# Last batch's router logits from folded weights, a listed end order, and a two-factor scaling on GpSimd

## The chip, the cores and the metric

One Trainium2 chip, one of its cores. The metric is the device time of one launch in microseconds, the median of several runs. Engines are named as the profile names them: PE (TensorE), DVE (VectorE), ACT (ScalarE), POOL (GpSimd), SP (the queue that issues most DMAs).

## What is computed

Eight batches of 112 rows of 256 numbers pass through two cross-attention layers, each with a residual feed-forward part. All in float32. Cut to what matters here, the end of it:

```python
x = x + tanh(g_xattn[1]) * L1_xattn(layernorm(x), ctx, ..., Wo, bo)   # attn_out @ Wo + bo
x = x + tanh(g_ffn[1]) * L1_ffn(layernorm(x), gate_w, gate_up_proj, down_proj)

def L1_ffn(x):                       # 8 experts, 2 per row
    probs = softmax(x @ gate_w.T)
    w, idx = top_k(probs, 2); w = w / sum(w)
    return sum over experts e: combine[:, e] * (silu(x @ g_e.T) * (x @ u_e.T)) @ dn_e.T
```

So the choice of experts for a row needs the row after the second attention's output projection `Wo`, its residual, and a layer norm (mean and variance over 256 columns).

## The kernel before

The kernel is one hand-scheduled program. `attention_order()` makes one list of stages for both attention layers: each stage of each batch gets a due time, the list is sorted by it, and every engine walks the same list and issues what of a stage is its own. A stage is ordered on an engine by its place in the list and across engines by semaphores. `expert_order()` is a second list for the experts.

First layer (stages `kp`, `spk`, `S0`, `max0`, `st`, `ex`, `V0`, `wo`): per batch, keys and queries are normed on the way. `kss` (DVE) sums squares, POOL takes the power -1/2 (line 1961), `ksc` (DVE, line 1207) scales, and `spk` (PE, line 603) transposes the result. `S0` are scores of four heads, `max0` (DVE) their maxima, `st` and `V0` the transposed scores and the values.

Second layer: batches 8 to 15 of the list (batch b is `n = 8 + b`), four pairs of heads each. `S` are scores (PE) with maximum (DVE) and exponential (ACT, with row sums), `sc` the scaling of the exponentials by 1/sum on POOL (line 2023; 56 operations, the last batch is scaled elsewhere), `T` transposes (PE, line 767) and copies by ACT and DVE, `V` the values, `aT` a copy, `wo` the output projection (PE, line 833), `res` the residual (DVE, lines 1305 and 1311).

Then the router of each batch: `stats` (DVE statistics, then an addition and a power on POOL, lines 1948 and 1950), `norm` (DVE, line 1179, rows minus mean times `rstd`), `xt` (two transposes on PE, line 561), `xtc` (ACT copies out of PSUM, and a copy of the normed rows), `rt0` (two matmuls with the gate weights `GW`, line 852), `rt1` (DVE maximum and index of the logits; ACT exponential), `rt2` (DVE one-hot rows `hot`, `chosen`), `rt3` (DVE gates), `rt4` (PE counts of rows per expert, line 862), `rt5` (DVE positions, lines 1466 to 1475; POOL then scatters the batch's rows by two indirect DMAs, line 2033). The last scatter of the last batch opens the experts: rows come back by DMA, `xin` transposes them (line 888).

Matmul results of these stages go to three PSUM banks (5, 6, 7) that a loop at the top of `build` hands out: a stage named in `BANK_USERS` takes the bank that the list empties first, and waits (`take`) until the stage named by `emptied_by` has released it. `WARM` names stages ahead of which `keep_warm` issues dummy transposes on PE (line 532): 18 ahead of `xt` of batch 7, 26 ahead of its `rt4`, 62 ahead of the first `xin`. `split` and `low` split expert 0's weights into two parts, on ACT and DVE.

Of the kernel before, what the change touches and what calls it, by code (L numbers as in the profile page):

```python
# [6 lines left out]
F = mybir.dt.float32  # L7
# [62 lines left out]
def f_(ap):  # L70
# [13 lines left out]
              "rt0", "rt4", "rb")  # L84


def emptied_by(stage, *i):
# [4 lines left out]
    if stage in ("kp", "v"):  # L92
# [62 lines left out]
        (12.99, 'stats', 3), (15.67, 'norm', 3), (12.71, 'xt', 3), (32.66, 'xtc', 3), (54.61, 'rt0'), (36.67, 'rt1'),  # L155
        (39.15, 'rt2'), (61.25, 'rt3'), (65.88, 'rt4'), (67.25, 'rt5'))
# [16 lines left out]
WARM = {("kp", 0, 1, 0): 36, ("spk", 0, 2): 24, ("xt", NB - 1, 3): 18, ("rt4", NB - 1): 26, ("xin", 0): 62,  # L173
# [5 lines left out]
def attention_order():  # L179
# [45 lines left out]
    for _, _, entry in sorted(timed):  # L225
        order.put(*entry)
# [60 lines left out]
def build(nc, A, out):  # L287
    ctx = ExitStack()
    with ctx:
# [31 lines left out]
        B = overlay(30720,  # L321
# [3 lines left out]
                     ("QA1", 448, F), ("QB1", 448, F), ("V01", 1536, F), ("CS1", 1504, FR), ("_5", 272, F), ("WO", 1024, F)],  # L325
# [25 lines left out]
        WO = tile("WO", 128, 4, 256)  # L351
# [12 lines left out]
        GW = sb("GW", [128, 2, NE])  # L364
        bias = sb("bias", [NQ, 3, D])

        PF = sb("P", [128, 5120])
        P = PF[0:NQ, 0:2048].rearrange("p (a b) -> p a b", a=4)
# [177 lines left out]
        def tensor_attention(e, w):  # L546
# [6 lines left out]
            for stage, *i in order.entries:  # L553
# [262 lines left out]
                elif stage == "wo":  # L816
# [18 lines left out]
                    t.then_inc(s("wo"), 1)  # L835
                elif stage == "f2":
# [226 lines left out]
        def tensor_small(e, w, x):  # L1063
# [34 lines left out]
            w.wait_ge(s("fold"), 1)  # L1098
# [26 lines left out]
        def vector_attention(e, w):  # L1125
            for stage, *i in order.entries:
# [172 lines left out]
                elif stage == "res":  # L1299
# [5 lines left out]
                    e.tensor_tensor(tt[:, b % 2, :], ps[0:NQ, bank(*src), 0:256], bias[:, bi, :],  # L1305
                                    ALU.add).then_inc(bank_sem(*src), 1)
                    if r != 2:
                        w.wait_ge(s("act0"), 2)
                        for sem_, v in emptied(src):
                            w.wait_ge(sem_, v)  # L1310
                        e.scalar_tensor_tensor(X[:, b, :], tt[:, b % 2, :], tg[0:NQ, gi:gi + 1], X[:, b, :],
                                               ALU.mult, ALU.add).then_inc(s("radd"), 1)
                elif stage == "radd":
# [113 lines left out]
        def vector_route(e, w, stage, b):  # L1427
# [4 lines left out]
            if stage == "rt1":  # L1432
# [5 lines left out]
            elif stage == "rt2":  # L1438

                for sem_, v in emptied(("rt0", b)):  # L1440
                    w.wait_ge(sem_, v)
# [35 lines left out]
        def vector_experts(e, w):  # L1477
# [10 lines left out]
            e.tensor_reduce(fold[:, :], ident[:, :].rearrange("p (g t) -> p t g", g=4), AX.X, ALU.add).then_inc(s("fold"), 1)  # L1488
# [113 lines left out]
        def scalar_attention(e, w):  # L1602
            for stage, *i in order.entries:
                if stage == "xtc":
                    b, r = i
                    w.wait_ge(s("xt"), o_("xt", b, r))
# [152 lines left out]
                elif stage == "S":  # L1759
                    p = pair(*i)  # L1760
                    if p >= 2:
                        w.wait_ge(s("tr"), 2 * p - 2)
                    elif p == 1:
                        w.wait_ge(s("av0"), NQUAD)
# [519 lines left out]
```

## Time and profile before

| | us |
|---|---|
| median of 3 runs (lowest to highest) | 576.65 (576.62 to 577.17) |
| the profiled execution | 575.9 |
| its span, first to last instruction | 574.1 |
| PE busy, sum of its instructions | 549.1 |
| POOL busy | 270.7 |
| DVE busy | 395.3 |

The page divides the span's busy time by engine and line; windows give the same for a stretch; the chain of waits follows the work that ended last backwards, from what released each step. A line such as `405.38 2.89 PE ps L532 x26` says that from 405.38 us on, 2.89 us of that chain were 26 instructions of line 532 on PE that write `ps` (PSUM). In a row of the timeline the two numbers are start and length, and brackets give the engine's idle time just before and what ended it.

### The profile page before, as it was taken

To read this page: it belongs to the slowest core of one execution; us is meant where nothing else is said; L and a number is where in the kernel's file an instruction comes from. 1 tells how busy PE (TensorE), PEld (TensorE's weight loads), DVE (VectorE), ACT (ScalarE), POOL (GpSimd) and SP (SyncE) were. 2 spreads that over 40 slices of the span, in tenths; PEclk is the share of its full clock that TensorE was granted. 3 is DMA by queue.
4 is the path that set the end of the run, shared out by engine and by line. 5 is a ranking of instruction groups with operands and counts; after the bars stand their busy time and mean duration, and the time that the engine had idled before them with its cause. 6 is when DMAs were issued, how large, how long until landed. Compare 5 with 4: busy or idle time off the path is not lost.

```text
span 574.1 us, 13540 instructions
## 1 busy us (share of the span) xinstructions
PE 549.1 (96%) x5538; PEld 473.2 (82%) x5538; DVE 395.3 (69%) x757; ACT 319.0 (56%) x630; POOL 270.7 (47%) x237
## 2 busy tenths in 40 slices
PE   8999999999989999999999999999899998999994
PEld 8776767777757888988898898878799996999994
DVE  7887467687788667768656756757476774677752
ACT  3454545655656566556756555566356574566631
POOL 2568548658650156647756654641311333142432
PEclk9999999999999999999999999999999999999998
DMA  8910660000000000000000000009381577177111
GB/s 257 361 52 2 276 243 3 1 3 1 3 2 1 1 2 1 10 1 25 18 9 18 9 25 2 25 2 389 121 269 56 212 258 242 23 253 261 18 13 24
DMA packets 22556, 50.14 MB, mean 87 GB/s; under 512 B 6304, under 2 KB 15568, under 8 KB 19152
## 3 DMA queue, kind: packets, MB, share of 16 engines
q1 hardware_dynamic: 17792, 44.42, 21.2%
q0 software_dynamic: 3456, 3.69, 3.5%
q10 hardware_dynamic: 1232, 1.01, 0.6%
q8 instruction: 49, 0.80, 0.6%
q14 instruction: 27, 0.22, 0.1%
HBM read 37.10 MB, written 12.52 MB: 86 GB/s over the span
## 4 chain that ended last, share of the span: by engine, by line
PE 74%; POOL 13%; DVE 7%; issue 3%; ACT 2%; DMA 1%; POOLq 0%; DVEq 0%
PE ps L65 15%; PE ps L66 14%; PE ps L67 14%; POOL sr L1961 6%; PE ps L767 4%; PE ps L785 4%; PE ps L755 4%; POOL P L2023 3%; PE ps L624 3%; DVE KN L1217 3%; PE ps L642 3%; PE ps L532 2%; PE ps L658 2%; PE ps L603 2%; POOL xs L2033 1%
## 5 line engine op out<-in xcount | busy, mean ns | idle before, releaser
L2023 POOL TENSOR_SCALAR P<-P,rinv 112x487 f32<-112x487 f32 x56 | 88.6, 1595 | 45.8 <-DVE rinv L1260 44.9
L65 PE MATMUL ps<-XGf,WH 128*128 128x256 f32 x252 | 71.4, 283 | 0.0
L66 PE MATMUL ps<-XGf,WH 128*128 128x256 f32 x252 | 71.3, 283 | 0.0
L67 PE MATMUL ps<-XGf,WL 128*128 128x256 f32 x252 | 71.3, 283 | 0.0
L1961 POOL TENSOR_TENSOR sr<-sv,mhalf 125x32 f32<-125x32 f32 x13 | 70.6, 5434 | 1.1
L1217 DVE TENSOR_REDUCE KN<-ps 112x4 f32<-112x1500 f32 x32 | 55.0, 1720 | 19.0 <-PE ps L624 18.8
L1585 DVE TENSOR_TENSOR WL<-WR,WH 128x1024 fp32r<-128x1024 f32 x48 | 57.2, 1220 | 12.7 <-ACT WH L1918 8.5
L437 POOL DMA_INDIRECT out<-WS,rows_i x16 | 28.7, 1792 | 63.4 <-ACT WS L1852 47.5
L1769 ACT ACTIVATE P<-ps,nm 112x487 f32<-112x487 f32 x64 | 41.9, 663 | 25.3 <-DVE nm L1252 25.3
L1706 ACT ACTIVATE P<-ps 125x1344 f32<-125x1344 f32 x32 | 41.4, 1293 | 21.4 <-PE ps L642 20.9
L1918 ACT ACTIVATE WH<-WR 128x1024 fp32r<-128x1024 f32 x48 | 48.7, 1050 | 0.1
L65 PEld LDWEIGHTS ps<-XGf,WH 128*128 128x128 f32 x252 | 48.4, 192 | 0.4 <-issue 0.4
L66 PEld LDWEIGHTS ps<-XGf,WH 128*128 128x128 f32 x252 | 48.4, 192 | 0.0
L67 PEld LDWEIGHTS ps<-XGf,WL 128*128 128x128 f32 x252 | 48.4, 192 | 0.0
L65 PE MATMUL ps<-HTf,CS 128*125 128x256 f32 (+1 forms) x120 | 44.5, 371 | 0.0
L1511 DVE TENSOR_TENSOR P<-P,ps 128x512 f32<-128x512 f32 x32 | 22.0, 687 | 32.4 <-PE ps L67 32.4
L1252 DVE TENSOR_REDUCE nm<-ps 112x1 f32<-112x487 f32 x64 | 38.2, 656 | 4.0 <-PE ps L755 3.9
L1837 ACT ACTIVATE P<-ps 128x512 f32<-128x512 f32 x32 | 19.0, 594 | 38.7 <-PE ps L67 36.6
L67 PE MATMUL ps<-HTf,CS 128*125 128x256 f32 (+1 forms) x120 | 39.1, 326 | 0.0
L65 PE MATMUL ps<-WH,HTf 128*128 128x256 f32 x128 | 36.9, 289 | 0.0
L66 PE MATMUL ps<-WL,HTf 128*128 128x256 f32 x128 | 36.2, 283 | 0.0
L67 PE MATMUL ps<-WH,HTf 128*128 128x256 f32 x128 | 36.2, 283 | 0.0
(280 smaller groups left out, 1510.4 us busy)
## 6 DMA issues: line engine op xcount, KB each, us to landing
WR<-in_gupT SPq DMA_DIRECT2D x16, 1024.0 KB, 7.7
WR<-in_dwnT SPq DMA_DIRECT2D x8, 1024.0 KB, 10.5
xs<-ZT SPq DMA_DIRECT2D x14, 516.0 KB, 6.0
CT<-in_ctxT SPq DMA_DIRECT2D x1, 2250.0 KB, 10.0
P<-xs SPq DMA_DIRECT2D x7, 256.0 KB, 10.4
Wk<-in_L_xattn_Wk SPq DMA_DIRECT2D x2, 512.0 KB, 11.1
Wv<-in_L_xattn_Wv SPq DMA_DIRECT2D x2, 512.0 KB, 11.5
out<-X SPq DMA_DIRECT2D x8, 112.0 KB, 1.9
```

The lines of the kernel that those rows point to most:

```text
L65: e.matmul(out, ah, bh, start=start, stop=False)
L66: e.matmul(out, ah, bl, start=False, stop=False)
L67: return e.matmul(out, al, bh, start=False, stop=stop)
L437: return e.indirect_dma_start(result, rows, src, None, bounds_check=NT - 1, oob_is_err=False, compute_op=ALU.add)
L1217: e.tensor_reduce(heads(KN[b % 2][0:NQ, 3, :])[:, 4 * k:4 * k + 4, 16], ps[0:NQ, 0:4, 0:NC], AX.X, ALU.max, negate=True).then_inc(s("smax" ...
L1252: e.tensor_reduce(nm[:, k:k + 1], ps[0:NQ, scores_bank(*i) + z, 0:487], AX.X, ALU.max, negate=True).then_inc(s("nm"), 1)
L1585: e.tensor_tensor(WL[x % 3][:, cs], WR[x % 3][:, cs], f_(WH[x % 2][:, cs]), ALU.subtract).then_inc(s("wl"), 1)
L1706: e.activation(PQ[:, q % 3, :].rearrange("p (g n) -> p g n", g=4), ps[0:125, 0:4, 0:3 * NQ], ACT.Exp).then_inc(s("ex"), 1)
L1769: e.activation(P[:, k, 0:487], ps[0:NQ, scores_bank(*i) + z, 0:487], ACT.Exp, bias=nm[:, k:k + 1], accum_out=rsum[:, k:k + 1] if i[0] < LA ...
L1918: e.activation(WH[x % 2][:, cs], WR[x % 3][:, cs], ACT.Copy).then_inc(s("wh"), 1)
L1961: e.tensor_tensor(sr[:, p, :], sv[:, p, :], mhalf[0:125, 0:32], ALU.pow).then_inc(s("sr"), 1)
L2023: e.tensor_scalar(P[:, k, 0:487], P[:, k, 0:487], rinv[:, k:k + 1], None, ALU.mult).then_inc(s("psc"), 1)
```

## The change

Three parts.

First, the last batch's expert choice. A layer norm followed by `GW` gives the same order of experts as the un-normed row times column-centred gate weights `GC`, since mean and positive scale drop out. So `rg`/`rgc` make `GC` (gate weights minus their column mean), `rw`/`rwc` multiply the transposed output weights `WoT` with `GC` and put the result as 8 further columns beside `WO`, and `rp`/`rpc` make the part `left` that comes from the row before the projection and from the bias `bo`. The last `wo` then has 264 columns, `res` of batch 7 adds one operation that forms `logit`, and `rt1` of batch 7 reads `logit`; ACT's exponential takes `rstd` as its scale. `xt` and `rt0` of batch 7 and the copy of `xtc` out of PSUM go; its copy of the normed rows stays. `WoT` and `bo` are two more loads. The three new matmul stages use the three banks.

Second, the end of the list is no longer sorted by due time but written out in `ENDING`. For batch 7, `rt1` and `rt2` now come before `norm`, `rt3` comes after `rt5`, and `rt5` of batch 6 directly after `stats` of batch 7; `rt4` of batch 6 follows `wo` on PE. The dummies are 14 ahead of the last `rt4`, none where `xt` was.

Third, the scaling on POOL has a second factor, 1.0.

```diff
+ENDING = (("v1", 7, 3), ("T", 15, 0), ("S", 15, 2), ("wo", 14), ("res", 6, 3), ("v1c", 7, 3), ("T", 15, 1),
+          ("S", 15, 3), ("stats", 6, 3), ("T", 15, 2), ("V", 15, 0), ("split", 0, 0), ("rv", 15), ("V", 15, 1),
+          ("norm", 6, 3), ("T", 15, 3), ("low", 0, 0), ("rb", 15), ("rbc", 15), ("V", 15, 2), ("xt", 6, 3),
+          ("xtc", 6, 3), ("V", 15, 3), ("aT", 15), ("rt0", 6), ("rt1", 6), ("rt2", 6), ("rt3", 6), ("split", 0, 1),
+          ("split", 0, 2), ("split", 0, 3), ("split", 0, 4), ("wo", 15), ("rt4", 6), ("res", 7, 3), ("stats", 7, 3),
+          ("rt5", 6), ("rt1", 7), ("rt2", 7), ("rt4", 7), ("norm", 7, 3), ("xtc", 7, 3), ("rt5", 7), ("rt3", 7),
+          ("split", 0, 5))
...
-WARM = {("kp", 0, 1, 0): 36, ("spk", 0, 2): 24, ("xt", NB - 1, 3): 18, ("rt4", NB - 1): 26, ("xin", 0): 62,
+WARM = {("kp", 0, 1, 0): 36, ("spk", 0, 2): 24, ("rt4", NB - 1): 14, ("xin", 0): 62,
         ("up", 0, 0): 10}
...
+    at(90.0, "rg")
+    at(92.0, "rgc")
+    at(110.0, "rw")
+    at(112.0, "rwc")
+    at(pair_at[12] + 1.0, "rp")
+    at(pair_at[12] + 2.0, "rpc")
...
+                        elif n == LAST_A:
+
+                            for sem_, v in emptied(("rw",)):
+                                w.wait_ge(sem_, v)
+                            t = e.matmul(ps[0:NQ, bk, 0:D + NE], aT[:, g * NQ:(g + 1) * NQ], WOG[:, g, :],
+                                         start=(g == 0), stop=(g == nt - 1))
...
+                elif stage == "rg":
...
+                    for k in range(2):
+                        t = e.matmul(ps[:, bk, 0:NE], mhalf[:, 0:1].to_broadcast([128, 128]), GW[:, k, :],
+                                     start=(k == 0), stop=(k == 1))
...
+                elif stage == "rw":
...
+                    for g in range(4):
+                        for k in range(2):
+                            t = e.matmul(ps[:, bk, g * NE:(g + 1) * NE], WoT[:, k, g * 128:(g + 1) * 128], GC[:, k, :],
+                                         start=(k == 0), stop=(k == 1))
...
+                elif stage == "rp":
...
+                    for k in range(2):
+                        e.matmul(ps[0:NQ, bk, 0:NE], XT[:, k, (NB - 1) * NQ:NB * NQ], GC[:, k, :], start=(k == 0),
+                                 stop=(k == 1))
+                    for k in range(2):
+                        t = e.matmul(ps[0:NQ, bk, NE:2 * NE], bo[:, k:k + 1].to_broadcast([128, NQ]), GC[:, k, :],
+                                     start=(k == 0), stop=(k == 1))
...
+                    if (b, r) == (NB - 1, 3):
+
+                        for sem_, v in emptied(("rp",)):
+                            w.wait_ge(sem_, v)
+                        t = e.scalar_tensor_tensor(logit[:, :], ps[0:NQ, bank(*src), D:D + NE], tg[0:NQ, 1:2],
+                                                   left[:, 0, :], ALU.mult, ALU.add)
...
+            if stage == "rt1" and b == NB - 1:
+
+                for sem_, v in emptied(("wo", LAST_A)):
+                    w.wait_ge(sem_, v)
+                e.max(m8[:, b, :], logit[:, :]).then_inc(s("rmax"), 1)
+                w.wait_ge(s("rmax"), b + 1)
+                e.max_index(ix[:, b, :], m8[:, b, :], logit[:, :]).then_inc(s("left"), 1)
+                e.tensor_tensor(gates[:, b, 3:4], m8[:, b, 1:2], m8[:, b, 0:1], ALU.subtract).then_inc(s("left"), 1)
...
+                    if b == NB - 1:
+                        w.wait_ge(s("left"), 4)
+                        w.wait_ge(s("rstd"), 2 * o_("stats", b, 3))
+                        e.activation(gates[:, b, 0:1], gates[:, b, 3:4], ACT.Exp,
+                                     scale=rstd[:, b:b + 1]).then_inc(s("rexp"), 1)
+                        continue
...
-                        e.tensor_scalar(P[:, k, 0:487], P[:, k, 0:487], rinv[:, k:k + 1], None,
+                        e.tensor_scalar(P[:, k, 0:487], P[:, k, 0:487], rinv[:, k:k + 1], 1.0, ALU.mult,
                                         ALU.mult).then_inc(s("psc"), 1)
...
+            e.dma_start(WoT, pk("WoT")).then_inc(s("in_wob"), 16)
+            e.dma_start(bo[:, :], A["boT"]).then_inc(s("in_wob"), 16)
```

The copies `rgc`, `rwc` and the three operations of `rpc` are on DVE. `WoT` lies in the first columns of the tile `P`, so the first exponential of the second layer also waits for `rw`.

## Rows read from the trace of the kernel before

**Rows 1.** The page, chain that ended last: shares of the span by engine.

```profile
PE 74%; POOL 13%; DVE 7%; issue 3%; ACT 2%; DMA 1%; POOLq 0%; DVEq 0%
```

**Rows 2.** Windows: stretch, length; busy PE, PEld, DVE, ACT, POOL (instructions); PEclk, DMA share, GB/s.

```profile
0.00:204.00 204.00, 193.86 (x2518) 148.37 (x2520) 150.39 (x249) 108.61 (x194) 108.20 (x93) 1.00 0.24 85
204.00:392.00 188.00, 186.24 (x1564) 160.72 (x1561) 128.42 (x330) 113.59 (x291) 112.49 (x104) 1.00 0.06 19
392.00:416.30 24.30, 21.22 (x213) 19.33 (x212) 14.35 (x52) 11.90 (x21) 5.76 (x8) 1.00 0.63 243
416.30:574.10 157.80, 147.75 (x1248) 144.78 (x1248) 102.14 (x128) 84.94 (x125) 44.23 (x32) 0.99 0.47 148
```

**Rows 3.** Chain of waits in order of time: start us, length us, what.

```profile
311.69 6.83 POOL P L2023 x4
...
395.81 0.92 PE ps L785 x16
...
398.81 1.97 PE ps L833 x8
...
402.24 0.19 DVE mv L1172
...
403.43 0.43 DVE XN L1179
...
405.38 2.89 PE ps L532 x26
...
411.18 2.58 DMA xs<-S,pos
```

**Rows 4.** Timeline of DVE, 398 to 410: start us, length us, instruction.

```profile
404.39 0.17 DVE L1466 TENSOR_TENSOR place<-ps,base 112x8 f32<-112x8 f32 x1 [0.55 <-PE ps L862]
...
405.01 0.17 DVE L1475 CAST pos<-pos_f 112x2 uint32<-112x2 f32 x1
405.42 0.18 DVE L1435 MAX8 m<-ps 112x8 f32<-112x8 f32 x1 [0.24 <-PE ps L852]
...
406.20 0.15 DVE L1450 TENSOR_SCALAR gates<-gates 112x1 f32<-112x1 f32 x1
...
406.71 0.21 DVE L1455 SCALAR_TENSOR_TENSOR S<-gates,tg 112x1 f32<-112x1 f32 x1
```

**Rows 5.** Timeline of POOL, the last two batches' scatters.

```profile
405.99 1.06 POOL L2033 DMA_INDIRECT xs<-XN,pos  x1 [2.60 <-DVE pos L1475]
407.36 0.95 POOL L2033 DMA_INDIRECT xs<-S,pos  x1 [0.30 <-issue]
409.93 0.94 POOL L2033 DMA_INDIRECT xs<-XN,pos  x1 [1.62 <-DVE pos L1475]
```

**Rows 6.** Instructions of single POOL lines: count, ns min/median/max, first and last start.

```profile
L2023 POOL TENSOR_SCALAR P<-P,rinv x56: 1503/1517/2320, 207.4 to 378.1; 112x487 f32<-112x487 f32 x56
...
L1957 POOL TENSOR_SCALAR sv<-ss x13: 216/639/1371, 27.3 to 156.3; 125x32 f32<-125x32 f32 x13
...
L1948 POOL TENSOR_SCALAR ve<-mv x24: 221/226/652, 79.6 to 402.5; 112x1 f32<-112x1 f32 x24
...
L2001 POOL CAST ones<-P x1: 289/289/289, 214.7 to 214.7; 112x128 bf16<-112x128 f32 x1
```

**Rows 7.** Waits of PE's weight loads (us, times, longest), 60 to 160, 204 to 392.

```profile
PEld ps L603 <- DVE KN L1207: 2.4, 5, 0.5
...
PEld ps L767 <- POOL P L2023: 2.3, 5, 0.7
```

**Rows 8.** Chain of waits, an earlier batch's logits in PE's stream.

```profile
299.44 0.30 PE ps L852 x4
```

**Rows 9.** Windows behind the last matmul, columns as in rows 2.

```profile
566.00:570.00 4.00, 0.06 (x1) 0.00 (x0) 0.48 (x1) 0.00 (x0) 3.10 (x2) 1.00 0.35 45
570.00:574.10 4.10, 0.00 (x0) 0.00 (x0) 0.00 (x0) 0.00 (x0) 0.00 (x0) 0.60 0.14 17
```

**Rows 10.** Timeline of PE, the first transposes of the experts.

```profile
416.26 0.66 PE L888 MATMUL ps<-ident,P 128*128 128x128 f32 x4 [0.57 <-DMA P<-xs]
```

More of the change, by code:

```diff
@@ L224, in attention_order @@
         at(pair_at[NPAIR - 4] + d, stage, 0, c)
-    for _, _, entry in sorted(timed):
+    at(90.0, "rg")
[4 more added lines that the diff above has]
+    at(pair_at[12] + 2.0, "rpc")
+    listed = [entry for _, _, entry in sorted(timed)]
+    cut = listed.index(ENDING[0])
+    assert set(listed[cut:]) == set(ENDING) and len(listed) - cut == len(ENDING)
+    for entry in listed[:cut] + list(ENDING):
         order.put(*entry)
@@ L364, in build @@
         GW = sb("GW", [128, 2, NE])
+        GC = sb("GC", [128, 2, NE])
+        bo = sb("bo", [128, 2])
+        left = sb("left", [NQ, 2, NE])
+        dev = sb("dev", [NQ, 1])
+        logit = sb("logit", [NQ, NE])
         bias = sb("bias", [NQ, 3, D])
         PF = sb("P", [128, 5120])
+        WoT = PF[:, 0:1024].rearrange("p (k n) -> p k n", k=2)
         P = PF[0:NQ, 0:2048].rearrange("p (a b) -> p a b", a=4)
@@ L1312, in vector_attention @@
                                                ALU.mult, ALU.add).then_inc(s("radd"), 1)
+                elif stage == "rgc":
+                    w.wait_ge(s("rfold"), 1)
+                    e.scalar_tensor_tensor(GC[:, :, :], ps[:, bank("rg"), 0:NE].unsqueeze(1).to_broadcast([128, 2, NE]),
+                                           1.0 / 128, GW[:, :, :], ALU.mult, ALU.add).then_inc(bank_sem("rg"), 1)
+                elif stage == "rwc":
+                    w.wait_ge(s("rfold"), 2)
+                    w.wait_ge(s("in_WO"), 16)
+                    e.tensor_copy(WG, ps[:, bank("rw"), 0:4 * NE].rearrange("p (g n) -> p g n", g=4)).then_inc(
+                        bank_sem("rw"), 1)
+                elif stage == "rpc":
+                    w.wait_ge(s("rfold"), 3)
+                    w.wait_ge(s("act0"), 2)
+                    w.wait_ge(s("rstd"), 2 * o_("stats", NB - 1, 2))
+                    e.tensor_scalar(left[:, 1, :], ps[0:NQ, bank("rp"), NE:2 * NE], tg[0:NQ, 1:2], None,
+                                    ALU.mult).then_inc(s("left"), 1)
+                    e.tensor_tensor(dev[:, :], ve[:, NB - 1:NB], rstd[:, NB - 1:NB], ALU.mult).then_inc(s("left"), 1)
+                    w.wait_ge(s("left"), 2)
+                    e.scalar_tensor_tensor(left[:, 0, :], ps[0:NQ, bank("rp"), 0:NE], dev[:, :], left[:, 1, :], ALU.mult,
+                                           ALU.add).then_inc(bank_sem("rp"), 1)
                 elif stage == "radd":
@@ L1605, in scalar_attention @@
                     b, r = i
[L1606 to L1609 removed]
+                    if (b, r) == (NB - 1, 3):
+                        w.wait_ge(s("norm"), o_("norm", b, r))
+                    else:
+                        w.wait_ge(s("xt"), o_("xt", b, r))
+                        e.activation(XT[:, :, b * NQ:(b + 1) * NQ],
+                                     ps[:, bank("xt", b, r), 0:2 * NQ].rearrange("p (k n) -> p k n", k=2),
+                                     ACT.Copy).then_inc(bank_sem("xt", b, r), 1)
                     if r == 3:
@@ L1764, in scalar_attention @@
                         w.wait_ge(s("av0"), NQUAD)
+                    for sem_, v in emptied(("rw",)):
+                        w.wait_ge(sem_, v)
                     for z in range(2):
```

49 lines of the change are left out of this document (33 added, 16 removed).

## The prediction, made blind

> **What bounds the kernel now.** The page's chain of work that ended last comes first [rows 1]: 74% of it runs through TensorE (PE) and 13% through POOL. An average over stages with different limits says little, so the windows by stage come next [rows 2]. In the first layer (0 to 204 us) PE is busy 193.9 us, in the second (204 to 392) 186.2 of 188.0, in the experts 147.8 of 157.8. All three are PE's, so PE work that is added there costs about what it takes. The stretch from 392 to 416.3 is different: its PE time includes 106 dummy transposes, and the chain in order of time [rows 3] runs from one engine to the next. The last batch's output projection ends at 400.78 (398.81 + 1.97); then come the norm's statistics, POOL's power, the normed rows, their transposes, the logits, 2.89 us of dummy transposes in PE's queue ahead of the prefix counts, the positions, and two scatters, the last of which lands 2.58 us after it starts. The experts wait for that. So whatever brings the start of the last scatter (411.18) forward brings the end forward by as much.
>
> Sums below are made against the profiled execution, 575.9 us (span 574.1 and 1.8 around it). The runs' median, 576.65, is 0.75 above it; I carry the differences over to the median.
>
> **The last batch's expert choice.** Removed behind the projection, for batch 7 only: two transposes, their copy, two logit matmuls, and the dependence of all that on statistics, power and norm. Added: 8 columns in four matmuls (1.97 x 8/256 = 0.06 us), one 112x8 operation on DVE in the `res` stage and one subtraction (0.2 and 0.15, the size of the small DVE rows in [rows 4]). I follow the new order engine by engine. Projection ends 400.84. Before, DVE's two residual operations and the statistics ended at 402.43 (402.24 + 0.19 [rows 3]); with the logit operation 402.65. Batch 6's positions, now behind the statistics, take 0.79 (404.39 to 405.18 [rows 4]); their counts on PE come straight after the projection and are ready. They end at 403.4. Maximum, index and the one-hot rows take 0.87 (405.42 to the start of the gate arithmetic at 406.20 and one short operation's end), with the subtraction about 0.95: 404.3. PE needs 0.35 for the counts, in which DVE does the norm (0.43); positions from 404.7 take 0.79, the gate arithmetic behind them 0.72 (406.20 to 406.92): the last operand is ready at 406.2.
>
> POOL is the other half. A scatter starts 0.81 us after its positions are ready (405.18 to 405.99), and a batch's pair occupies POOL 2.32 us (405.99 to 408.31) [rows 5]. Batch 6's pair therefore runs from 404.2 to 406.5. Batch 7's first scatter can start at 406.2 + 0.81 = 407.0, just behind it, its second 1.25 later at 408.2. Against 411.18 that is **3.0 us earlier**; bounds 2.2 (POOL serves its 0.8 us only after batch 6's pair) and 3.6 (nothing but operands counts).
>
> What hides the rest: the norm, the copy of the normed rows on ACT (0.4) and the exponential lie beside positions and gates; if they are not ready by 406.2 each costs its own length. On ACT `split(0,4)` now stands ahead of that exponential and waits for expert 0's third weight transfer; were that late, the exponential and the copy queued behind it would be too, and DVE's gates with them. On DVE the statistics of batch 6 move ahead of one copy of `T`; it ends some 0.6 later, and its reader on PE, `V` of the third pair, starts only at 395.81 [rows 3], behind other PE work: no cost. The dummy transposes ahead of the last counts go from 26 to 14 (0.11 each by the 2.89 us row): with 1.6 us they end at about 402.6, before the one-hot rows, so they cost nothing where 26 cost 2.
>
> **The scaling with two factors.** POOL multiplies P by 1/sum 56 times, median 1517 ns for 487 elements [rows 6]. The second factor is 1.0. No row shows multiply-multiply; the nearest two-operation form is `sv` (multiply, add), and its shortest takes 216 ns for 32 elements, while the one-operation form takes 221 for a single element and a 128-element cast 289. From 221 at 1 element to 1517 at 487 the one-operation form costs 2.7 ns an element; at that rate 32 elements would take 0.3 us, not 0.216. With the cast it lies on one line: (289 - 216) / 96 = 0.76 ns an element on a base near 0.19, which gives 0.56 us for 487. Ends: 0.56 and, with the whole 216 ns put on elements, 3.3. I take 0.65, near the cast, since that is the row of the same kind of traffic (one operand in, one out). What it is worth: PE's weight loads waited for this operation five times, 2.3 us in all [rows 7]. The rest of its 88.6 us is hidden behind PE. With both operations of a pair 1.7 us shorter all five waits vanish; next late is PE itself. **-2.0 us**.
>
> The Trainium skill ("GPSIMD Engine Reference", section 3.1) says that a loop body with up to two operations an element is bound by the port at 1.03 cycles of 1.2 GHz. By that rule the one-factor form would take about 0.42 us plus its dispatch already and the second factor would change nothing. The row with 1517 ns contradicts the first half; the second half is a rival below.
>
> **What is paid ahead.** `rg` (2 matmuls), `rw` (8) and `rp` (4) have 8 moving columns, so their weight loads set the time. Two such matmuls take 0.30 us in a stream [rows 8]; a dummy transpose, one load of 128 columns, 0.11 [rows 3]. `rp`, in the second layer: 0.6 (4 x 0.15) to 0.9 (8 loads at 0.11), nothing hides it, **+0.65**. `rg` and `rw` stand in the first layer between `V0` and `wo`/`v`, in the stretch where PE later waits for POOL's power through DVE's `ksc` (five times, 2.4 us, so about 0.4 each [rows 7]). `rg` (0.3 to 0.45) vanishes in that wait. `rw` takes 1.2 (4 x 0.30) to 1.8 (16 loads at 0.11), less 0.4: **+1.2**, ends 0.7 and 2.1. That weights broadcast with step zero (`rg`, half of `rp`) load like others no row shows; at twice the price +0.8.
>
> Each of the three also takes one of three PSUM banks. While `rg` holds its bank, `spk` of batch 5 takes banks freed only by ACT's `vc` and DVE's `rgc`; `rgc` stands behind `ksc` on DVE, for which `spk` waits anyway. I count nothing. `rpc`'s three DVE operations (0.15 to 0.3) are in a stage where DVE is busy 128 of 188 us. The 0.5 MB of `WoT` go last in SP's start list and are first used in the middle of the first layer; the exponentials' wait for `rw` and the projection's are long met.
>
> Sum: -3.0 - 2.0 + 0.65 + 1.2 = -3.15, from 576.65 to **573.5 us**.
>
> **Rivals.**
> 1. The second factor does nothing (POOL stays at 1.5 us): -3.0 + 0.65 + 1.2 = -1.15, 575.5. For it: 1/sum is a column of scalars, which `sv` has not, and that may be what makes the form slow. Against: the 216 ns. Chance 0.20.
> 2. Slower: the two-operation form with a scalar column is the longer loop. The five waits lie in three runs of four operations each; one stands in [rows 3] as 6.83 us from 311.69 on. So each 0.1 us on one operation adds some 1.2; from 1.62 us an operation the change loses. At one more operation's share, 2.3 us, it adds about 9: 582 to 586. For it: pow on POOL is slow too; against: the same 216 ns. Chance 0.10.
> 3. The clock. 18 dummies go altogether, 12 more with them, and PE's pause before the experts grows from 0.6 us [rows 10] to about 1.9 (62 dummies end at 411.3, rows arrive at about 413.2). If the granted clock fell to its lower level (1.2 GHz), the first 4 us of expert work would take up to twice as long: 573.5 + 3 = 576.5. Against: after the last matmul at 566 the clock still reads 1.00 (2.4 GHz) up to 570 with PE busy 0.06 us, and falls only behind that [rows 9]. Chance 0.07. The Trainium skill ("TensorE: Matmul & The Clock Gate", Part 1) holds that the throttled state is the default and activity releases it; these rows agree, and by the rule fewer dummies are a risk.
> 4. The first layer pays more: with a bank fewer `spk` or `qt2` waits for ACT or DVE, or the broadcast loads are slow: +2 more, 575.5. Chance 0.10.
> 5. The forecast, 0.53; its own range 572.2 to 574.8.
>
> **Numbers.** A measurement of this kernel can tell about 0.2% (1.15 us) from no change, so faster means under 575.5 and slower over 577.8. The forecast counts as faster; rivals 1 and 4 lie on the border and go half to faster, half to same; rival 3 goes to same; rival 2 to slower, with a few hundredths of the others. That gives faster 0.66, same 0.21, slower 0.13. The range 572.0 to 577.0 leaves out rival 2 and small rests on both sides.
>
> **What would show it.** Right: the last scatter starts some 3 us sooner after the projection's end than before (10.4 us); scaling near 0.65 us and no PE wait for it; three small matmul groups of 0.3, 1.2 to 1.8 and 0.6 us; PE's granted clock 1.00 through the experts' start. Wrong: POOL's scaling at or over 1.5 us; POOL still in batch 6's scatter when batch 7's operands are ready by more than 0.5 us; a lower clock at the first expert; or PE waiting for a bank near `rg` and `rw`.

## The result, and the profile after

| | before | after |
|---|---|---|
| median of 4 runs each, us (lowest to highest) | 576.63 (576.40 to 577.17) | 571.49 (571.40 to 571.70) |
| ratio of the medians, 95% interval | | 0.991 (0.989 to 0.992) |
| the profiled execution, us | 575.9 | 571.4 |
| its span, us | 574.1 | 569.6 |
| POOL busy, us | 270.7 | 223.5 |

The kernel became 5.1 us faster; the prediction had 3.15 and a range that ended at 572.0. To see where that comes from, the span is cut at five places that both kernels have: the first transposed scores of the first layer, `st` (start; the expectation of e12_rw_twice calls them the first scores), the first scaling on POOL (first layer), the start of the last output projection (second layer), the first transposes of the experts (tail), the end (experts). Windows cut there, before, and then after; columns as in rows 2:

```profile
0.00:27.85 27.85, 25.08 (x150) 21.31 (x150) 21.58 (x50) 11.06 (x22) 10.87 (x25) 1.00 0.92 306
27.85:207.40 179.55, 172.18 (x2408) 129.23 (x2409) 131.46 (x206) 99.79 (x178) 97.34 (x70) 1.00 0.13 49
207.40:398.81 191.41, 189.25 (x1612) 164.03 (x1610) 131.04 (x337) 115.81 (x297) 113.55 (x106) 1.00 0.09 34
398.81:416.26 17.45, 14.77 (x124) 13.81 (x124) 9.04 (x40) 7.44 (x11) 4.69 (x6) 1.00 0.48 172
416.26:574.10 157.84, 147.79 (x1248) 144.82 (x1248) 102.19 (x128) 84.94 (x125) 44.23 (x32) 0.99 0.47 148
```

```profile
0.00:27.39 27.39, 24.62 (x150) 20.83 (x150) 21.59 (x50) 11.06 (x22) 10.88 (x25) 1.00 0.93 296
27.39:209.18 181.79, 174.45 (x2428) 131.51 (x2429) 131.67 (x208) 99.56 (x178) 97.34 (x70) 1.00 0.14 54
209.18:398.92 189.74, 188.99 (x1619) 164.37 (x1618) 128.38 (x340) 115.94 (x297) 66.59 (x106) 1.00 0.10 34
398.92:413.36 14.44, 12.30 (x88) 11.56 (x89) 9.22 (x42) 7.20 (x10) 4.72 (x6) 0.88 0.58 211
413.36:569.60 156.24, 146.53 (x1250) 143.53 (x1248) 102.02 (x128) 84.97 (x125) 43.93 (x32) 0.99 0.48 149
```

The differences are start -0.46, first layer +2.24, second layer -1.67, tail -3.01, experts -1.60: together -4.50, which is 569.6 - 574.1. In the experts nothing was changed, so nothing was expected there; instructions are as many (1248 to 1250), but PE is busy 1.3 us less.

One sum of these rows is worth making. The folded weights and the new order win 3.01 us in the tail. Ahead of it they cost 2.24 in the first layer and 1.04 in the second, which is its -1.67 less the -2.71 that the scaling alone brings there (e3_scale_only below). Together that is +0.3: beside a profile of the old order in which the clock held, these two parts of the change gain nothing, and the gain is the scaling's and the experts'. Beside profiles of the old order in which the clock fell (below) they are worth 1.2 to 1.5.

The chain that ended last, by engine, answers to rows 1:

```profile
PE 84%; POOL 6%; DVE 6%; issue 2%; ACT 2%; POOLq 0%; DVEq 0%
```

POOL's share fell from 13% to 6%: behind the scaling PE is what is left of the second layer (188.99 busy of 189.74).

The tail itself went as the working said. No run has the folded weights without the new order, or the reverse, so how the 3.01 splits between the two is not shown. Timeline of POOL after, the last two batches' scatters, and from the chain of waits after the rows around the end of the tail:

```profile
404.20 1.06 POOL L2144 DMA_INDIRECT xs<-XN,pos  x1 [0.48 <-issue]
405.57 0.94 POOL L2144 DMA_INDIRECT xs<-S,pos  x1 [0.30 <-issue]
406.85 0.95 POOL L2144 DMA_INDIRECT xs<-XN,pos  x1 [0.34 <-issue]
408.11 0.94 POOL L2144 DMA_INDIRECT xs<-S,pos  x1 [0.30 <-issue]
```

```profile
398.92 2.02 PE ps L861 x8
...
404.87 8.65 PE ps L557 x62
413.53 0.44 PE ps L952 x4
```

The predicted starts were 407.0 and 408.2 for the last two scatters; they are 406.85 and 408.11. Batch 6's pair now stands directly ahead of batch 7's, as worked out. What is new is the second row of the chain: the 62 dummies take 8.65 us instead of 6.96, and the first transposes follow them directly instead of waiting for the rows as in [rows 10]. The 62 dummies before, the last counts after with PE's pause ahead of them, and the granted clock in the windows of the tail after (PEclk is the third number from the end):

```profile
408.73 6.96 PE L532 MATMUL ps<-ident 128*128 128x128 f32 x62 [0.42 <-issue]
```

```profile
404.35 0.17 PE L926 MATMUL ps<-chosen,tri 112*128 112x8 bf16 x1 [1.80 <-DVE chosen L1546]
```

```profile
404.00:406.00 2.00, 1.32 (x12) 1.26 (x13) 1.78 (x12) 1.54 (x4) 1.50 (x2) 1.00 0.19 68
406.00:408.00 2.00, 2.00 (x12) 2.00 (x11) 0.88 (x5) 1.43 (x2) 1.46 (x2) 0.50 0.32 97
...
409.00:410.00 1.00, 1.00 (x10) 1.00 (x9) 0.00 (x0) 0.00 (x0) 0.04 (x1) 0.80 0.35 106
410.00:412.00 2.00, 2.00 (x21) 2.00 (x20) 1.28 (x2) 0.00 (x0) 0.00 (x0) 1.00 0.14 21
```

So the clock did fall to its lower level (0.50, 1.2 GHz) behind a pause of PE of 1.80 us ahead of the last counts, and was back before the experts.

The first layer pays more than expected. Timeline of PE before at three places that both kernels have (ahead of `rg`, between `rg` and `rw`, behind `rw`), with a wait for POOL's power through DVE; then after, with `rg` (L873) and `rw` (L884):

```profile
107.14 1.12 PE L578 MATMUL ps<-WS,XT 128*112 128x256 f32 x4
...
128.87 1.12 PE L578 MATMUL ps<-WS,XT 128*112 128x256 f32 x4
...
135.24 1.07 PE L603 MATMUL ps<-ident,KN 125*128 125x125 f32 x8 [0.31 <-DVE KN L1207]
...
138.70 0.36 PE L561 MATMUL ps<-ident,XN 112*128 112x112 f32 x2
```

```profile
106.67 1.12 PE L603 MATMUL ps<-WS,XT 128*112 128x256 f32 x4
...
111.03 0.51 PE L873 MATMUL ps<-GW,mhalf 128*128 128x8 f32 x4
...
128.85 1.12 PE L603 MATMUL ps<-WS,XT 128*112 128x256 f32 x4
...
132.25 1.95 PE L884 MATMUL ps<-GC,P 128*128 128x8 f32 x16
134.05 1.10 PE L864 MATMUL ps<-WS,S 128*112 128x256 f32 x4
...
138.12 0.90 PE L649 MATMUL ps<-KT,QA 32*112 32x375 f32 x8 [0.31 <-ACT P L1809]
...
140.47 0.35 PE L586 MATMUL ps<-ident,XN 112*128 112x112 f32 x2
```

After minus before is -0.47, -0.02 and +1.77 at the three places: `rg` costs 0.45 and `rw` 1.79, together the 2.24 of the whole stretch. `rw` alone lasts 1.80 (132.25 to 134.05). The wait for DVE's `KN` (0.31) is gone, and one of the same length for ACT's `P` stands two stages behind it: the wait was not taken up, it moved. From 60 to 160 us PE waits 1.5 us for this `KN` and 0.7 for `P` before, 0.8 and 1.3 after.

The scaling after, from the costliest groups (busy, mean ns):

```profile
L2134 POOL TENSOR_SCALAR P<-P,rinv 112x487 f32<-112x487 f32 x56 | 40.6, 738 | 58.1 <-DVE rinv L1324 57.5
```

Its median is 687 ns, where [rows 6] had 1517; 0.65 us was predicted. No wait of PE for it, as in [rows 7], is left.

### The profile page after: what moved, and what is told of

Its sections match the earlier page's. It is cut to its first block, busy times and chain, and to the rows that moved or that the text cites. A ratio compares the mean times of both kernels' runs of the same rounds, so it can differ in the third digit from the quotient of the medians.

```text
span 569.6 us, 13534 instructions
## 1 busy us (share of the span) xinstructions
PE 546.9 (96%) x5530; PEld 471.8 (83%) x5530; DVE 392.9 (69%) x764; ACT 318.7 (56%) x629; POOL 223.5 (39%) x237
## 4 chain that ended last, share of the span: by engine, by line
PE 84%; POOL 6%; DVE 6%; issue 2%; ACT 2%; POOLq 0%; DVEq 0%
PE ps L65 16%; PE ps L67 15%; PE ps L66 15%; PE ps L810 5%; PE ps L792 5%; PE ps L780 5%; POOL sr L2072 4%; PE ps L667 4%; PE ps L649 4%; PE ps L557 3%; DVE KN L1281 3%; PE ps L683 2%; ACT P L1809 2%; PE ps L628 1%; PE ps L586 1%
## 5 line engine op out<-in xcount | busy, mean ns | idle before, releaser
L2134 POOL TENSOR_SCALAR P<-P,rinv 112x487 f32<-112x487 f32 x56 | 40.6, 738 | 58.1 <-DVE rinv L1324 57.5
L65 PEld LDWEIGHTS ps<-XGf,WH 128*128 128x128 f32 x252 | 47.4, 188 | 0.4 <-issue 0.4
L66 PEld LDWEIGHTS ps<-XGf,WH 128*128 128x128 f32 x252 | 47.4, 188 | 0.0
```

Of the source, the lines that this page charges most:

```text
L65: e.matmul(out, ah, bh, start=start, stop=False)
L66: e.matmul(out, ah, bl, start=False, stop=False)
L2134: e.tensor_scalar(P[:, k, 0:487], P[:, k, 0:487], rinv[:, k:k + 1], 1.0, ALU.mult, ALU.mult).then_inc(s("psc"), 1)
```

## The experiments

Each is compared by the five stretches, since these repeat from kernel to kernel where code and addresses are the same: within 0.1 us in the two layers, 0.3 in the experts. The start differs by up to 1 us from run to run. All in us, from one profiled execution each:

| | start | first layer | second layer | tail | experts | median or single time |
|---|---|---|---|---|---|---|
| before | 27.85 | 179.55 | 191.41 | 17.45 | 157.84 | 576.63 |
| after | 27.39 | 181.79 | 189.74 | 14.44 | 156.24 | 571.49 |
| e1_layout | 26.80 | 179.53 | 191.40 | 19.10 | 156.37 | 575.14 |
| e2_shift128 | 27.00 | 179.54 | 191.45 | 18.91 | 156.20 | 575.18 |
| e3_scale_only | 27.21 | 179.55 | 188.70 | 17.33 | 157.71 | 572.81 |
| e4_one_factor | 26.86 | 181.77 | 192.53 | 14.44 | 156.50 | 573.79 |
| e5_behind | 27.03 | 179.53 | 191.45 | 19.20 | 157.99 | 577.02 (one run) |
| e6_shift256 | 27.30 | 179.54 | 191.40 | 18.95 | 157.71 | 576.75 (one run) |
| e7_shift64 | 27.04 | 179.58 | 191.35 | 18.91 | 153.62 | 572.28 (one run) |
| e8_warm | 27.02 | 181.73 | 189.71 | 14.51 | 156.33 | 571.25 |
| e9_offset64 | 27.52 | 181.80 | 189.76 | 14.34 | 153.48 | 568.75 |
| e10_xgf64 | 27.83 | 179.65 | 191.41 | 17.62 | 156.39 | 574.74 (one run) |
| e11_shift32 | 27.39 | 179.59 | 191.49 | 19.08 | 155.05 | 574.40 (one run) |
| e12_rw_twice | 27.79 | 184.87 | 189.72 | 14.33 | 156.19 | 574.69 (one run) |

Beside e1 to e4 the kernel before ran 19 times on the same chip: median 576.45, from 574.75 to 578.18.

**Where the experts' gain comes from.** Two theories: A, the new tiles push others to other addresses in SBUF, and PE's matmuls run at another pace there; B, something in the changed stages or in the order of instructions. The first run takes the addresses alone.

e1_layout, the kernel before with the addresses of the changed one:

```diff
-        B = overlay(30720,
+        B = overlay(30752,
...
-("_5", 272, F), ("WO", 1024, F)],
+("_5", 272, F), ("WO", 1056, F)],
...
-        WO = tile("WO", 128, 4, 256)
+        WO = tile("WO", 128, 4, D + NE)[:, :, 0:D]
...
         GW = sb("GW", [128, 2, NE])
+        GC = sb("GC", [128, 2, NE])
+        bo = sb("bo", [128, 2])
+        left = sb("left", [NQ, 2, NE])
+        dev = sb("dev", [NQ, 1])
+        logit = sb("logit", [NQ, NE])
```

> The kernel before with every SBUF tile at the address that it has in the changed kernel (the overlay 32 floats longer, WO with 264 columns of which 256 are used, the five small tiles allocated and never touched) and nothing else changed. It asks where the unforeseen part of the gain lies: from the first transposes of the experts to the end the kernel before takes 157.8 us and the changed one 156.1, one expert 17.70 and 17.53, though the expert code is the same. Theory A (addresses): the step from expert to expert falls to 17.53 here too, and the time to about 576.6 - 1.6 = 575.0. Theory B (something in the changed stages ahead of the experts, or in the order of instructions): the step stays at 17.70 and the time at 576.6 within 0.3.

Measured: the step is 17.53 (444.60 to 462.13), the experts take 156.37, and the two layers are as before within 0.02. Theory A holds, B falls: the addresses alone bring the whole 1.6 us of the experts. The ratio to before is 0.997 (0.995 to 0.999). Between the medians that is 1.3 us instead of 1.6, for the tail of e1's profiled execution is 1.65 longer, which is taken up below. Among executions whose mean granted clock was 0.991 to 0.994 it is 575.23 (median of 7) against 576.83 (median of 12): 1.6.

e2_shift128, only the overlay longer:

```diff
-        B = overlay(30720,
+        B = overlay(30752,
```

> The kernel before with the overlay 32 floats longer, and nothing else: every tile allocated behind it (HTf and XGf, the experts' split operands, among them) lies 128 bytes further on, while the experts' weights WH and WL stay. In the changed kernel P and all behind it lie 352 bytes further on. If theory A holds and the place of XGf and HTf against the weights is what counts: step 17.53, time about 575.0, as in e1_layout. If the place of P, of the row tiles or of the small tiles counts: step 17.70 and 576.6. Theory B: 17.70 and 576.6.

Measured: step 17.53 or 17.54, experts 156.20, ratio 0.998 (0.997 to 1.000). The 128 bytes that the overlay gives to everything behind it do it all; the further 224 of the small tiles add nothing.

e5_behind, 128 bytes behind HTf and XGf:

```diff
+        behind = sb("behind", [128, 32])
         GW = sb("GW", [128, 2, NE])
```

> The kernel before with an unused tile of 128 bytes a partition between the tile XT and GW, and nothing else: P, from which the experts' rows are transposed, and everything behind it move by 128 bytes; HTf and XGf, the experts' split operands, stay where they were. In e2_shift128 all of these moved together and the step from expert to expert fell from 17.70 to 17.53. If the place of XGf or HTf decides: 17.70. If that of P or of the small tiles decides: 17.53.

Measured: step 17.71, experts 157.99. The place of P and the small tiles doesn't matter; that of HTf or XGf does.

e6_shift256, e7_shift64 and e11_shift32, other lengths of the overlay:

```diff
-        B = overlay(30720,
+        B = overlay(30784,
```

> The kernel before with the overlay 64 floats longer, and nothing else: HTf, XGf and all behind them move by 256 bytes instead of 128. If it is the distance to the weights counted in multiples of 256 bytes that decides (0 before, 128 in e2_shift128): the step is 17.70 again. If the absolute place decides (any move off the old one helps): 17.53.

Measured: step 17.71, experts 157.71, as before. So it isn't that any move helps: 256 bytes bring nothing.

```diff
-        B = overlay(30720,
+        B = overlay(30736,
```

> The kernel before with the overlay 16 floats longer, and nothing else: HTf, XGf and all behind them move by 64 bytes. If an offset of 128 bytes against the weights is what helps: 17.70. If any offset against them within 256 bytes helps: 17.53 or less.

Measured: steps of 17.11 to 17.26, experts 153.62: 4.2 us less than before, more than twice the gain of 128 bytes. The second hypothesis holds, at a size that neither had foreseen.

```diff
-        B = overlay(30720,
+        B = overlay(30728,
```

> The kernel before with the overlay 8 floats longer, and nothing else: HTf, XGf and all behind them move by 32 bytes. So far 0 and 256 bytes gave a step of 17.71, 128 gave 17.53, 64 gave 17.12 and 17.26 in turn. If the gain depends on the lowest set bit of the offset (the smaller the better): under 17.2. If it grows with the distance from a multiple of 128: between 17.2 and 17.7.

Measured: steps of 17.38 to 17.40, experts 155.05. The lowest set bit is not the rule; 32 bytes lie between 0 and 64, and 128 between 64 and 256.

e10_xgf64, the one operand without the other:

```diff
+        between = sb("between", [128, 16])
         WS, XGf = overlay(3584, [("WS", 3584, F)], [("XGf", 3584, FR)]).values()
```

> The kernel before with 64 unused bytes a partition between HTf and XGf: XGf and all behind it move by 64 bytes, HTf stays. XGf is the moving operand of the 96 gate and up matmuls of an expert, HTf the stationary one of its 48 down matmuls; the weights are the other operand of both. If an operand's offset against the weights sets the pace of its own matmuls: those of the form XGf, WH fall from 283 to 279 ns mean as in e7_shift64 and those of the form WH, HTf stay at 283 (288 the first of three); the step is about 17.70 minus two thirds of 0.52 = 17.35. If one of the two tiles carries the whole effect: 17.18 or 17.70.

Measured: step 17.52, experts 156.39. Instructions by line and form, the second of the three products in up (moving XGf, stationary WH) and in down (moving WL, stationary HTf); count, busy, mean ns. Before:

```profile
L66 PE MATMUL ps<-XGf,WH 128*128 128x256 f32 x252 | 71.3, 283 | 0.0
L66 PE MATMUL ps<-WL,HTf 128*128 128x256 f32 x128 | 36.2, 283 | 0.0
```

e7_shift64, both tiles moved by 64 bytes:

```profile
L66 PE MATMUL ps<-XGf,WH 128*128 128x256 f32 x252 | 70.1, 278 | 0.0
L66 PE MATMUL ps<-WL,HTf 128*128 128x256 f32 x128 | 35.8, 279 | 0.0
```

e10_xgf64, XGf alone:

```profile
L66 PE MATMUL ps<-XGf,WH 128*128 128x256 f32 x252 | 70.3, 279 | 0.0
L66 PE MATMUL ps<-WL,HTf 128*128 128x256 f32 x128 | 36.2, 283 | 0.0
```

The matmuls whose operand moved are shorter, the others are not. That an operand's place sets the pace of its own matmuls alone does not follow, and the size was missed: the step lost 0.19 instead of 0.35. The starts of successive matmuls in PE's timeline from 428 to 540 us (means, gaps over 0.16 us left out) show where it is missing. Those of up follow each other in 120.0 ns before, 117.8 in e10_xgf64 and 116.25 in e7_shift64; those of down in 119.8, 119.8 and 116.5. So moving XGf alone brings the matmuls of up 2.2 ns closer together where e7_shift64 brings them 3.75, though their mean duration falls about as far; the rest comes only when HTf, which up does not read, moves too. Why is open.

What makes the pace depend on the offset is not shown by any run. An up matmul's weight load takes 192 ns in the kernel before and 188 in e7_shift64, but 188 also in e2_shift128, which gains less than half as much. The weights moved in none of these runs, so whether it is the offset against them or the address of HTf and XGf by itself that counts is open too. The Trainium skill ("SBUF — State Buffer", SBUF: two separate sides) says of PE, ACT and a pair of DVE's ports that they "never wait on anyone"; nothing in it makes 64 bytes matter. Read so, it would have left the experts at 157.8 in every one of these runs; the measured 153.6 decides.

**What the scaling is worth.** e3_scale_only:

```diff
-                        e.tensor_scalar(P[:, k, 0:487], P[:, k, 0:487], rinv[:, k:k + 1], None,
+                        e.tensor_scalar(P[:, k, 0:487], P[:, k, 0:487], rinv[:, k:k + 1], 1.0, ALU.mult,
```

> The kernel before with the second factor 1.0 in POOL's scaling, and nothing else. By the prediction's term: the operation takes about 0.7 us instead of 1.52, the five waits of the transposes' weight loads for it (2.3 us) go, the time falls by 2.0 to 574.6. Rival: PE is held up behind them by something next in line (exponentials on ACT, maxima on DVE), and less than 1.2 comes off: 575.5 or more. The expert step should stay at 17.70, since no address moves; if it falls to 17.53, theory A is wrong.

Measured: 572.81, ratio 0.995 (0.993 to 0.997). Of the 3.6 us between the medians the profiles show 2.71 in the second layer (191.41 to 188.70); the rest between them is 0.64 in the start and 0.25 in tail and experts. The expert step stays at 17.70 (440.81 to 458.51), the scaling takes 688 ns, and no wait of PE for it is left. The mechanism is the predicted one and its price is larger. What makes the form with two factors the faster one is open.

e4_one_factor, the changed kernel with the same line back:

```diff
-                        e.tensor_scalar(P[:, k, 0:487], P[:, k, 0:487], rinv[:, k:k + 1], 1.0, ALU.mult,
+                        e.tensor_scalar(P[:, k, 0:487], P[:, k, 0:487], rinv[:, k:k + 1], None,
```

> The changed kernel with the scaling back to one factor. If the parts of the change add up: 571.5 + 2.0 = 573.5, scaling 1.52 us, waits for it back (about 2.3 us), the expert step still 17.53. If the faster scaling is worth more or less beside the new stages (rp stands in the second layer, where the waits are): 572.5 or 574.5.

Measured: 573.79, second layer 192.53, 2.79 longer than after. Waits of PE for it in e4_one_factor (us, times, longest), on the weight loads and on the matmuls:

```profile
PEld ps L792 <- POOL P L2134: 2.5, 5, 0.7
PE ps L792 <- POOL P L2134: 1.6, 5, 0.6
```

The five waits are back, and the expert step stays 17.53 (443.34 to 460.86 is 17.52). So the scaling is worth 2.7 to 2.8 in either surrounding. Five waits at that are 0.55 each, more than the 0.46 to 0.50 for which the weight load itself is seen waiting. What the change adds to this stretch is read from the same runs: with the old scaling 192.53 - 191.41 = 1.12, with the new 189.74 - 188.70 = 1.04. `rp`'s eight records stand from 282.7 to 283.6 in the trace of after, 0.9 of it; where the other 0.1 to 0.2 lies was not found.

**The clock in the tail.** e8_warm:

```diff
-WARM = {("kp", 0, 1, 0): 36, ("spk", 0, 2): 24, ("rt4", NB - 1): 14, ("xin", 0): 62,
+WARM = {("kp", 0, 1, 0): 36, ("spk", 0, 2): 24, ("rt4", NB - 1): 30, ("xin", 0): 62,
```

> The changed kernel with 30 dummy transposes ahead of the last counts instead of 14. In the changed kernel PE pauses 1.80 us ahead of those counts, the granted clock falls to 0.50 at about 406, the 62 dummies behind take 8.65 instead of 6.96 us, and the first transposes of the experts start when the dummies end (413.36) instead of when the rows come. If the pause brings the fall: 30 dummies close it (they end some 0.2 before the counts), the 62 take 6.96 again, the first transposes wait for the rows and start 0.2 to 0.4 sooner: 571.2, and in the runs where both fall, more. If the clock falls by chance (in e1_layout and e2_shift128 it fell with the old dummies, in the kernel before and e3_scale_only it did not): the 62 still take 8.65 in some runs and the time stays at 571.5.

Measured: 571.25 (570.84 to 571.51). Timeline of PE:

```profile
404.41 6.99 PE L557 MATMUL ps<-ident 128*128 128x128 f32 x62 [0.33 <-DVE base L1567]
412.97 0.66 PE L952 MATMUL ps<-ident,P 128*128 128x128 f32 x4 [1.57 <-DMA P<-xs]
```

The dummies are at full pace again and PE then waits 1.57 us for the rows, but the tail is 14.51, not shorter than the 14.44 with the fallen clock. The expected 0.2 to 0.4 was wrong, and the expected 571.2 was met for another reason: the profiled execution is shorter by its start alone (27.02 instead of 27.39). In the changed kernel the slow dummies lie beside the scatters and the fetch, and end just when the rows come. Whether 14 or 30 dummies stand there matters for the clock: the mean granted clock is 0.993 to 0.995 in all eight executions with 14 dummies (after and e4_one_factor) and 0.996 to 0.998 in all eight with 30 (e8_warm and e9_offset64). But the pause does not always bring the fall: in e12_rw_twice the same 1.80 us pause is there, the 62 dummies take 6.99 and the tail 14.33.

The kernel before is not so safe. Its 26 dummies stand on the chain ahead of the counts. In before, e3_scale_only and e10_xgf64 they take 3.04 and the tail 17.3 to 17.6; in e1, e2, e5, e6, e7 and e11, with the same code in the tail, 4.66 to 4.70 and the tail 18.9 to 19.2. Before, then e1_layout, and its window with the granted clock:

```profile
405.24 3.04 PE L532 MATMUL ps<-ident 128*128 128x128 f32 x26
```

```profile
404.16 4.70 PE L537 MATMUL ps<-ident 128*128 128x128 f32 x26
```

```profile
406.00:408.00 2.00, 2.00 (x11) 2.00 (x10) 0.00 (x0) 1.98 (x2) 0.96 (x1) 0.50 0.29 87
```

So a fall costs the old order 1.6 us and the new one nothing that is seen. Why the same code has it in some executions and not in others is not shown. In the 19 runs of the kernel before, the seven with a mean granted clock of 0.996 to 0.998 took 574.75 to 575.74 us and the twelve with 0.991 to 0.994 took 576.15 to 578.18. The change's other 0.6 us (5.14 between the medians, 4.50 between the profiled executions) fits it, since before's profiled execution had no fall and its runs do in part; that share was not measured by itself.

**What the folded weights cost.** e12_rw_twice:

```diff
-                    for g in range(4):
+                    for g in (0, 1, 2, 3, 0, 1, 2, 3):
```

> The changed kernel with the eight matmuls of rw issued twice over, with the same result. In the changed kernel the first layer, counted from the first scores (27.39) to the first scaling (209.18), is 2.24 us longer than before, where the prediction had 1.2. If the matmuls' own time is what is paid (16 records from 132.25 to 134.05, 0.1125 each) and no wait of PE takes any of it up: that stretch grows by 1.80 to 183.6. If part of the 2.24 is a bank or a load that rw waits for, or if the power waits behind it take some up: by less, down to 0.6.

Measured: the first layer takes 184.87, 3.08 more than after. Neither theory's number fits. Timeline of PE, and a window with the granted clock:

```profile
132.65 3.74 PE L884 MATMUL ps<-GC,P 128*128 128x8 f32 x32
136.24 1.14 PE L864 MATMUL ps<-WS,S 128*112 128x256 f32 x4
...
137.60 0.41 PE L67 MATMUL ps<-HTf,CS 128*125 128x256 f32 x1
137.82 0.41 PE L65 MATMUL ps<-HTf,CS 128*125 128x256 f32 x1
```

```profile
138.00:139.00 1.00, 1.00 (x12) 0.77 (x14) 0.36 (x1) 0.30 (x1) 1.00 (x1) 0.50 0.00 0
```

The 32 records last 3.59 (132.65 to 136.24), 1.79 more than the 16 did: that is what the loads take. The other 1.3 goes with the clock: behind 3.6 us of these 8-column matmuls it falls to 0.50, and the following matmuls start 0.215 us apart instead of 0.12. With one pass of 1.80 us it stays at 1.00, and the layer takes 181.73 to 181.80 in all four profiles that have one. The two prices are not cleanly split, for PE's waits for `KN` and `P` from 60 to 160 us shrink meanwhile from 2.1 us in after to 1.6.

**A kernel that beats both.** e9_offset64, the changed kernel with 30 dummies and four small tiles allocated elsewhere:

```diff
-WARM = {("kp", 0, 1, 0): 36, ("spk", 0, 2): 24, ("rt4", NB - 1): 14, ("xin", 0): 62,
+WARM = {("kp", 0, 1, 0): 36, ("spk", 0, 2): 24, ("rt4", NB - 1): 30, ("xin", 0): 62,
...
+        GC = sb("GC", [128, 2, NE])
+        bo = sb("bo", [128, 2])
+        left = sb("left", [NQ, 2, NE])
+        logit = sb("logit", [NQ, NE])
         S2, HTf = overlay(4096, [("S2", 4096, F)], [("HTf", 4096, FR)]).values()
...
         GW = sb("GW", [128, 2, NE])
-        GC = sb("GC", [128, 2, NE])
-        bo = sb("bo", [128, 2])
-        left = sb("left", [NQ, 2, NE])
         dev = sb("dev", [NQ, 1])
-        logit = sb("logit", [NQ, NE])
```

> The changed kernel with 30 dummy transposes ahead of the last counts, as in e8_warm, and four of its small tiles (GC, bo, left, logit) allocated ahead of S2/HTf instead of behind GW, which puts HTf and XGf at 64 bytes past a multiple of 256, as in e7_shift64, where the stretch from the experts' first transposes to the end took 153.6 us against 157.8 in the kernel before and 156.2 in the changed one. If the offset within 256 bytes is what counts, whatever the absolute place (HTf lies 256 bytes further on than in e7_shift64): that stretch takes 153.6 here too and the time is 571.25 - 2.6 = 568.6. If the absolute place counts: 156.2 or 157.8, and 571.2 or more.

Measured: 568.75 (568.36 to 568.92), ratio to before 0.986 (0.984 to 0.989), experts 153.48. First transposes of two successive experts, before, after, and e9_offset64:

```profile
444.31 0.60 PE L888 MATMUL ps<-ident,P 128*128 128x128 f32 x4
462.02 0.60 PE L888 MATMUL ps<-ident,P 128*128 128x128 f32 x4
```

```profile
441.17 0.60 PE L952 MATMUL ps<-ident,P 128*128 128x128 f32 x4
458.70 0.60 PE L952 MATMUL ps<-ident,P 128*128 128x128 f32 x4
```

```profile
440.74 0.60 PE L952 MATMUL ps<-ident,P 128*128 128x128 f32 x4
458.00 0.60 PE L952 MATMUL ps<-ident,P 128*128 128x128 f32 x4
```

The steps are 17.71, 17.53 and 17.26. HTf lies 256 bytes further on than in e7_shift64, and the effect is the same: it is the offset within 256 bytes that counts. By the sizes in the code, HTf and XGf lie whole multiples of 256 bytes behind the weights in the kernel before, and 64 bytes past one here.

## Why the prediction was right or wrong

The sum, term by term, against the profiled executions:

| step | predicted | measured |
|---|---|---|
| tail | -3.0 | -3.01 |
| scaling | -2.0 | -2.71 (e3), -2.79 (e4 against after) |
| `rp` | +0.65 | +1.04 to +1.12 |
| `rg` and `rw` | 0 and +1.2 | +0.45 and +1.79 |
| experts | 0 | -1.60 |
| start | 0 | -0.46, by chance |

- **The step that failed** is the sentence "whatever brings the start of the last scatter (411.18) forward brings the end forward by as much". It takes the 157.8 us of the experts as given because their code isn't touched. Two of their operands were: the room for the 8 further columns beside WO puts HTf and XGf 128 bytes further on, and e2_shift128 shows the whole 1.6 us from that alone. The diff holds it (the overlay 32 floats longer); the trace of before couldn't price it, but the prediction doesn't name it as unknown, and no rival has it. In the sum it is a term put at nothing without a reason, and it measured -1.60.
- **Luck in the rest.** Without the 1.60 the time would have been about 573.1, near the forecast, but not because the terms held. Those that the prediction counted come to -2.44 instead of -3.15; a start 0.46 shorter and the 0.64 by which the medians lie further apart than the profiled executions, neither of them foreseen, make up for it. For the folded weights and the new order together it had -1.15, and they come to about +0.3.
- **The tail** was right in mechanism and size. Order, dummies and POOL's part held (14 dummies end at 402.55, worked out 402.6; last scatter 408.11, worked out 408.2).
- **The scaling** was right in mechanism, and the value of 0.65 us taken between 0.56 and 3.3 came close (0.69). It rests on a cast and on the shortest of the `sv` operations, not on a row of this form, so that it came so close is partly luck. Mis-sized was what the five waits are worth: 2.0 taken from 2.3 seen at the weight loads, 2.7 to 2.8 measured. That the Trainium skill ("GPSIMD Engine Reference", section 3.1) prices one and two operations an element alike is contradicted for this form by 1517 against 687 ns. Rivals 1 and 2 fall with it.
- **What is paid ahead** was priced too low, by 0.4 to 0.5 for `rp`, which lies above its own upper end of 0.9, and by 1.0 for the other two. First, 0.30 us for two 8-column matmuls was read from the chain of waits [rows 8], which cuts a piece where the next one takes over. Each such matmul is two records, each record one load of 0.11, so two matmuls take 0.45; the other bound, 16 loads for `rw`, 1.8, was the right one. Second, "`rg` vanishes in that wait" and "less 0.4" for `rw`: the wait for the power moved to ACT's exponentials, which hang on the same PE. So `rg` and `rw` cost their full 0.45 and 1.79, and in e12_rw_twice a second pass of `rw` lasts another 1.79.
- **Rival 3, the clock.** The clock did fall, but ahead of the last counts and not at the first experts, and without its price. The argument from [rows 9] that the clock outlasts a long pause holds only at that place; ahead of the counts a pause of 1.80 us was followed by a fall in some executions. The low clock ends between 409 and 410, before the experts, where the rival had put 4 us of it. The pause that it meant, between the 62 dummies and the experts, is there in e8_warm, e9_offset64 and e12_rw_twice (1.40 to 1.57 us), and the experts take as long as without it (156.33 and 156.19 against 156.24; 153.48 against 153.62 in e7_shift64). The Trainium skill ("TensorE: Matmul & The Clock Gate", Part 1) says that the slow matmuls at a start vary in number from run to run of one kernel. The trace agrees: the 36 dummies at the start take 5.66 to 7.05 us. In the old order's tail, too, the clock falls in six profiles and not in three, with the same code there.
- **Rival 4** asked for a bank or slow broadcast loads as the cause of a dearer first layer. The price (+2 more) was half right (+1.0 more), the cause wrong: no wait for a bank shows, and `rg` and `rp`, with broadcast weights, cost no more per record than `rw`.

## What to carry to other kernels

A change that allocates a tile changes every address behind it: ask which hot operands move, and measure an unused tile of the same size before the gain or loss is put down to the code. Add up what a change pays in the stages that the bounding engine fills before counting what it wins at the end: here 3.3 us paid ahead took back the 3.0 won in the tail. A wait of the bounding engine hides added work only if what it waits for doesn't itself hang on that engine. Count small matmuls by their records and loads, not by a piece of the chain, and look in several profiles for a clock that falls in some and not in others before a term of 1 to 2 us is believed.

## What the hardware showed that was not expected

- The pace of the experts' 128x256 matmuls depends on where HTf and XGf lie within 256 bytes. With them a multiple of 256 bytes behind the weights (the kernel before, and 256 bytes further on) an expert takes 17.71 us; at 32 bytes past that it takes 17.39, at 64 17.1 to 17.3, at 128 17.53. Other offsets, and moving the weights, were not tried.
- The second factor 1.0 makes POOL's scaling of 112x487 faster, 1517 to 687 ns, although it does more; why is not shown.
- A stretch of 3.6 us in which PE is busy throughout with 8-column matmuls was followed by a granted clock of 0.50, in the one run that had it; 1.80 us of them were not, in the profile after.
